# An attention and expert layer on one core: each step of the attention gets its own moment in a batch

## The chip, the cores and the metric

The kernel runs on one core of a Trainium2 chip. The metric is the device time of one execution in microseconds, as the median of several runs. A core has five engines that each run their own list of instructions in order and wait for one another by semaphores: TensorE (PE in the rows, PEld for its weight loads), VectorE (DVE), ScalarE (ACT), GpSimd (POOL) and SyncE (SP), which only issues DMAs here.

## The reference, cut to what matters

The input has 8 batches of 512 tokens, 256 wide, in fp32. Three blocks follow each other, each with a residual and a layer norm:

```python
x = layernorm(x + sliding_window_attn(x))     # 16 heads of 16, window 64, softmax over at most 64 keys
x = layernorm(x + cross_attn(x, ctx))         # 16 heads of 16, rotary q and k, all 512 keys of ctx, mask
x = layernorm(x + experts(x))                 # argmax router, 8 experts, 256 -> 704 -> 256, silu(g) * u
```

In each attention: `scores = q k^T / 4`, softmax, `out = attn v`, then a projection with `wo` (or `W_c`).

## The kernel before

The first phase does both attentions as one stream of 16 "batches": numbers 0 to 7 are the sliding-window attention of the eight batches, 8 to 15 their cross attention. The second phase is the experts; the change does not touch it.

**Steps.** A batch is cut into steps, each named by two letters, the batch and an index. All five engines walk through the same list `steps` (made by `all_steps`) and each issues its own part of every step, so the place of a step in the list is its place in the queue of every engine that takes part in it. The steps are:

- `LD` loads the transposed rows of a batch (SyncE), `LR` loads the residual rows into `y` (SyncE). `SP` (two of them) splits the loaded rows into a high and a low part on VectorE. `XT` (cross only, two) transposes the rows of the middle result, copied out by ScalarE and VectorE.
- `HQ`/`PQ` and `HK`/`PK` (four each) are the two halves of the projections to q, and to k and v, for 128 tokens: six matmuls, copied out by ScalarE. GpSimd then builds from the copy a "stack" of the high and low parts (`build_stack`, lines 391 to 448; in cross attention with the rotation).
- `FQ` and `FK` (eight each) transpose a pair of heads: four small matmuls, copied out by ScalarE into `qp` (lines 652 and 653) or by VectorE into `kp` (line 753).
- `S1` is one item of the first score pass, which only finds the maximum of each row: matmul at line 558 (cross) or two at line 564 (sliding), then the maximum on VectorE at line 782 or 789. A group of four heads has 16 items in a cross batch and 8 in a sliding one, and there are four groups.
- `MN` writes the negated maxima of a group into the q stack (VectorE, lines 799 and 801). `MA` and `MD` transpose them into `qp`; ScalarE copies `MA`, VectorE copies `MD` (lines 750 and 751).
- `S2` is one item of the second pass: scores with keys on the partitions (line 582 or 588), which now hold the maximum already, and the exponential on ScalarE (line 671). In sliding batches GpSimd masks the result with two instructions (lines 880 and 884).
- `PV` multiplies four finished items by v (line 612) into the one bank `po`; `OE` copies `po` out (ScalarE, line 677) when a group is complete; `TO` transposes that and VectorE divides by the sums (lines 758 and 761); `TP` transposes the attention output, `HO`/`OU` project it, and VectorE adds it to `y` (line 770).
- `LN` (0 to 15) are the steps of the layer norm on VectorE, each waiting for the one before; the last also makes SyncE store `y`. `RX` and `LG` (cross only) compute the router's logits from `y`.
- `NW`, `NL`, `TB` are done once: the second set of weights and the tables of the rotation.

**What limits how far the engines may drift apart.** An `S1` item waits until the maximum of the item two before it is taken (line 555), since there are two banks. An `S2` item waits until the exponential of the item two before it is done (line 579). The exponential writes into one of 8 buffers, and waits for the `PV` that used the buffer eight items ago (line 664). The kinds in `FREES` (`XT PQ PK FQ FK MA MD TO TP OU RX LG`) share three banks, in turn: a step waits until the step three turns before it has been copied out, by the engine that `FREES` names (`free_bank`, line 455).

**The order before.** `PLAN` says for a batch at which slot of which group a step stands: `(1, "FK", 0, 4)` in the first list is `FK 4` of this batch in slot 1, `(2, "SP", 1, 0)` is `SP 0` of the coming batch. A slot is one `S2` item, then one `S1` item, then the steps planned for it. The second pass runs one group behind: while group g of batch b is current, `S2` works on group g-1. `S1` runs 4 items ahead of the slots. For a neighbour of the other kind the slot number is scaled by the ratio of the lengths (`planned`, line 138).

I count slots from the start of a batch: 0 to 31 in a sliding batch (8 in a group), 0 to 63 in a cross batch (16 in a group). `S2` item i of group g of a batch then stands in slot 8(g+1)+i or 16(g+1)+i, so the last group falls into the next batch.

Of the kernel before, what the change touches and what calls it, by code (L numbers as in the profile page):

```python
# [38 lines left out]
GROUPS, GH = 4, 4  # L39
# [36 lines left out]
PLAN = (  # L76

    [
# [18 lines left out]
    ],  # L97

    [
# [21 lines left out]
    ],  # L121
)


BATCHES = 2 * BATCH


def is_cross(b):

    return b >= BATCH  # L130


# [5 lines left out]
def planned(b, g, back):  # L138

    at = b + back  # L140
    if not 0 <= at < BATCHES:
        return []
    scale = slots_in(b) / slots_in(at)
    return [(int(when * scale), kind, at, *rest) for when, kind, of, *rest in PLAN[is_cross(at)][g] if of == back]

# [1314 lines left out]
```

How the kernel before makes its waits and increments, by code:

```python
        def weight_high(act, n):  # L357
            columns, stage, landed = weight_parts[n]
            act.wait_ge(landed, 16 * (1 + n // 3))
            act.activation(w_hi[:, :, columns], stage, ACT.Copy).then_inc(w_high, 1)
# [1 line left out]
        def weight_low(dve, n):  # L362
            columns, stage, _ = weight_parts[n]
            dve.wait_ge(w_high, n + 1)
            dve.tensor_tensor(w_lo[:, :, columns], stage, w_hi[:, :, columns].bitcast(FP32),
                              ALU.subtract).then_inc(w_split, 1)
# [1 line left out]
        def wait_for(eng, semaphores, label, kind, b, *rest):  # L368
            if 0 <= b < BATCHES:
                eng.wait_ge(semaphores[kind], count[(label, kind, b, *rest)])
# [19 lines left out]
        def build_stack(eng, s, rotated):  # L391
            kind, b, t = s
            is_key = kind == "PK"
            wait_for(eng, act_took, "act_took", *s)
            stack = by_head((kx if is_key else qx)[:, b % 2])
            cross = is_cross(b)
            at = (b - BATCH) * T
            if t == 0 and cross and not is_key:
                eng.wait_ge(tables_made, 1)
            if t == 0:
                if is_key and cross:
                    eng.tensor_copy(stack[:, :, :, MASK_ROW:MASK_ROW + 2],
# [69 lines left out]
            def part(s):  # L474
# [14 lines left out]
                if kind == "XT":  # L489
                    if i == 0:
                        pe.wait_ge(x_loaded, 16 * (b - BATCH + 1))
                    for t in range(T):
# [404 lines left out]
        @block.sync  # L897
# [37 lines left out]
            for s in steps:  # L935
                part(s)
            sp.wait_ge(stored, 16 * BATCHES)
```

## Time and profile before

| what | value |
|---|---|
| time, median of 3 runs | 1552.53 us (1550.6 to 1555.78) |
| the profiled execution, its own time | 1549.36 us |
| its span, first to last instruction | 1547.6 us |
| mean granted TensorE clock | 0.943 |
| sliding batches in steady state, store to store | 51.6 to 54.5 us |
| passage from sliding to cross (store of batch 5 to store of batch 6) | 84.8 us |
| cross batches in steady state, store to store | 81.4 us (one 82.8) |
| from the last store of the attention to the end (experts) | 393.1 us |

The profile is of one execution. A batch is measured here from one issue of the store of `y` to the next; these are the moments 129.44, 181.08, 232.68 and so on. The busy time of TensorE is modelled from the starts of its instructions, so it also counts time in which an instruction only runs out.

### The profile page before, as it was taken

What the parts mean: (1) busy time and instruction counts of PE and PEld (TensorE: products, weight loads), DVE (VectorE), ACT (ScalarE), POOL (GpSimd) and SP (SyncE); (2) the same over time, 40 slices, a digit from 0 to 9 for tenths busy, and PEclk for the clock granted to TensorE, in tenths of its full rate; (3) what the DMA queues carried; (4) which work ended last, traced back from release to release, by engine and by line L of the source; (5) the groups of instructions that cost most, each with busy time, mean ns of one, the idle gap of its engine ahead of it and who ended that gap; (6) DMA issues with size and microseconds to landing.
All of it is one profiled execution on the core that took longest, in us unless ns stands there. A gap on an engine that the chain in (4) does not pass through costs nothing. (4 is left out here: it accounts for less than half of the span.)

```text
span 1547.6 us, 28504 instructions
## 1 busy us (share of the span) xinstructions
PE 1388.9 (90%) x8893; PEld 985.1 (64%) x8894; DVE 1108.9 (72%) x3397; ACT 809.4 (52%) x1597; POOL 671.2 (43%) x1178
## 2 busy tenths in 40 slices
PE   5898899889758989999999999999963999999996
PEld 4787788778646656565656655655532666666664
DVE  6789988988748787878787778787824455555554
ACT  3567666666625676767677676767630121212120
POOL 4676677667594808080716253440001132323231
PEclk9899999899868999999999999999985999999998
DMA  1101101110101010101010100000009400001010
GB/s 55 51 2 42 42 2 42 43 42 2 62 1 55 1 55 1 55 1 55 1 55 1 55 1 28 29 1 28 14 28 338 141 29 29 27 28 32 27 31 10
DMA packets 41773, 59.73 MB, mean 39 GB/s; under 512 B 3406, under 2 KB 30672, under 8 KB 41649
## 3 DMA queue, kind: packets, MB, share of 16 engines
q1 hardware_dynamic: 37904, 48.84, 9.7%
q0 software_dynamic: 3744, 9.31, 2.0%
q8 instruction: 68, 1.11, 0.3%
q14 instruction: 57, 0.46, 0.1%
HBM read 45.56 MB, written 13.50 MB: 38 GB/s over the span
## 5 line engine op out<-in xcount | busy, mean ns | idle before, releaser
L671 ACT ACTIVATE probs<-att_s 128x512 f32<-128x512 f32 (+2 forms) x768 | 407.3, 554 | 168.5 <-PE att_s L582 112.3
L782 DVE TENSOR_REDUCE row_max<-att_s 128x1 f32<-128x512 f32 x512 | 340.1, 684 | 79.2 <-PE att_s L558 76.7
L582 PE MATMUL att_s<-qp,kp 128*128 128x512 f32 x512 | 231.0, 453 | 9.9 <-ACT probs L671 4.6
L558 PE MATMUL att_s<-kp,qp 128*128 128x512 f32 x512 | 212.8, 416 | 14.6 <-DVE row_max L782 13.3
L612 PE MATMUL att_po<-probs,vx 128*17 128x512 f32 (+2 forms) x2048 | 191.0, 470 | 27.3 <-POOL probs L884 27.0
L789 DVE CUSTOM_DVE_ANT_0 att_s<-att_s,band 128x192 f32<-128x192 f32 x512 | 172.8, 380 | 50.2 <-PE att_s L564 46.8
L582 PEld LDWEIGHTS att_s<-qp,kp 128*128 128x128 f32 x512 | 96.6, 189 | 116.7 <-ACT probs L671 85.2
L652 ACT ACTIVATE qp<-att_wk 64x512 fp32r<-64x512 f32 x192 | 113.2, 590 | 77.2 <-PE att_wk L519 76.4
L880 POOL TENSOR_SCALAR_AFFINE_SELECT probs<-probs 128x256 f32<-128x256 f32 x256 | 111.0, 433 | 87.4 <-ACT probs L671 87.3
L519 PE MATMUL att_wk<-ident_r,qx 128*128 128x128 f32 x1024 | 123.8, 254 | 12.1 <-DVE kp L753 6.0
L408 POOL MEMSET qx<- 128x128 f32 x16 | 3.4, 215 | 302.6 <-ACT raw L646 302.6
L519 PEld LDWEIGHTS att_wk<-ident_r,qx 128*128 128x128 f32 x1024 | 106.3, 144 | 42.7 <-issue 20.3
L1166 ACT ACTIVATE moe_xT<-moe_x 128x256 f32<-128x256 f32 x39 | 15.0, 384 | 218.1 <-PE moe_x L1115 218.1
L564 PE MATMUL att_s<-kp,qp 128*128 128x192 f32 x512 | 114.2, 308 | 14.0 <-DVE row_max L789 10.8
L558 PEld LDWEIGHTS att_s<-kp,qp 128*128 128x128 f32 x512 | 97.9, 191 | 44.1 <-DVE row_max L782 33.6
L1354 POOL DMA_INDIRECT moe_xg<-x_dram,moe_now x39 | 41.1, 1055 | 194.1 <-DVE moe_y L1296 190.9
L1154 PE MATMUL moe_d<-moe_wd,moe_hT 128*128 x468 | 116.7, 392 | 3.7 <-issue 3.7
L884 POOL TENSOR_SCALAR_AFFINE_SELECT probs<-probs 128x256 f32<-128x256 f32 x256 | 107.5, 420 | 17.5
L653 ACT ACTIVATE qp<-att_wk 64x512 fp32r<-64x512 f32 x192 | 113.6, 592 | 2.3
L588 PE MATMUL att_s<-qp,kp 128*128 128x192 f32 (+1 forms) x512 | 111.8, 302 | 3.0 <-ACT probs L671 2.9
L1154 PEld LDWEIGHTS moe_d<-moe_wd,moe_hT 128*128 128x128 f32 x468 | 86.9, 192 | 33.3 <-issue 16.9
L1125 PE MATMUL moe_g<-moe_wg,moe_xT 128*128 x312 | 101.4, 469 | 0.5 <-ACT moe_xT L1166 0.5
(185 smaller groups left out, 2796.7 us busy)
## 6 DMA issues: line engine op xcount, KB each, us to landing
x_dram<-y SPq DMA_DIRECT2D x16, 512.0 KB, 3.3
moe_wg<-in_gate_w SPq DMA_DIRECT2D x8, 704.0 KB, 7.7
moe_wu<-in_up_w SPq DMA_DIRECT2D x8, 704.0 KB, 9.3
moe_wd<-in_down_w SPq DMA_DIRECT2D x8, 640.0 KB, 10.1
kv_raw<-in_xT SPq DMA_DIRECT2D x8, 512.0 KB, 4.6
y<-in_x SPq DMA_DIRECT2D x8, 512.0 KB, 4.2
kv_raw<-in_ctxT SPq DMA_DIRECT2D x8, 512.0 KB, 4.8
x_in<-x_dram SPq DMA_DIRECT2D x8, 512.0 KB, 5.6
```

The source lines that it names most:

```text
L519: last = pe.transpose(bank_r[:, t * P:(t + 1) * P], stacks[:, b % 2, t, i * P:(i + 1) * P], ident_r[:])
L558: last = pe.matmul(out, qp[:, h, j * P:(j + 1) * P], kp[:, h // 2, :], start=True, stop=True)
L564: last = pe.matmul(out[:, at:at + SPAN], qp[:, h, t * P:(t + 1) * P], kp[:, h // 2, keys:keys + SPAN], start=True, stop=True)
L582: last = pe.matmul(out, kp[:, h // 2, j * P:(j + 1) * P], qp[:, h, :], start=True, stop=True)
L588: last = pe.matmul(out[:, half * SPAN:half * SPAN + n], kp[:, h // 2, t * P:(t + 1) * P], qp[:, h, t * P:t * P + n], start=True, stop=True)
L612: last = pe.matmul(out, vx[:, b % 2, t, GH * g + c, :], p, start=(t == 0), stop=(t == T - 1), tile_position=(0, 32 * c), skip_group_check= ...
L652: act.activation(qp[r:64, 2 * i, :], bank[r:64, :], ACT.Copy)
L653: act.activation(qp[64 + r:P, 2 * i + 1, :], bank[64 + r:P, :], ACT.Copy)\
L671: act.activation(out, in_, ACT.Exp, scale=SCALE).then_inc(probs_ready[kind], 1)
L782: dve.reduce_max(row_max[:, g % 2, c, j:j + 1], s1[:, i % 2, :], axis=AX.X)\
L789: last = dve.tensor_tensor_reduce(out=seen, in0=seen, in1=band[:, 1 if t == 0 else 0, :], scale=1.0, scalar=MASKED, op0=ALU.add, op1=ALU.m ...
L1154: last = pe.matmul(d_ps[:, 0:D], hT[0:n, (s - 1) % 2, k, :], wd[0:n, bass.ds(e, 1), k, :], start=(k == 0), stop=(k == HC - 1))
```

## The change

`PLAN`, `planned` and `group_steps` go. In their place `AT` holds, for a sliding and for a cross batch, a moment for every step of every kind, as a number of slots from the start of the batch (negative: in the batch before; beyond the end: in the next, or the one after). `moment` turns it into a place on one line, scaling the part that lies in a neighbour by the ratio of the lengths. `S2` keeps its whole slot numbers. `S1` stands 5 items (sliding) or 9 items (cross) ahead, where it was 4, and .05 behind the whole number. `all_steps` sorts everything by place. The set of steps is the same (3022), no instruction is added or removed, and the parts that the engines do for a step are untouched.

```diff
-PLAN = (
-    [
-        [(1, "FK", 0, 4), (1, "FQ", 0, 4), (2, "SP", 1, 0), (2, "PV", -1, 2, 1), (2, "OE", -1, 2),
...
+AT = (
+    dict(
+        FK=(-5.96, -5.01, -0.7, 4.33, 8.52, 11.14, 13.37, 21.2,),
+        FQ=(-7.55, -5.59, -2.71, 0, 2.45, 2.76, 8.09, 21.01,),
+        SP=(-42.32, -29.41,),
+        PV=(13.95, 19.64, 23.94, 28.03, 31.99, 34.8, 38.11, 40.91,),
+        OE=(19.04, 28.68, 36.93, 41.49,),
+        MN=(3.61, 11.81, 18.14, 27.46,),
+        TO=(23.8, 36.91, 40.95, 42.48,),
+        MA=(5.81, 13.33, 22.12, 30.97,),
+        MD=(6.39, 13.62, 19.56, 31.12,),
+        HQ=(-25.53, -21.86, -17.88, -12.12,),
+        PQ=(-25, -21.75, -17.01, -11.16,),
+        HK=(-22.21, -19.7, -15.94, -10.62,),
+        PK=(-21.94, -19.2, -14.27, -10.54,),
+        TP=(47.56, 47.75,),
+        HO=(50.83, 51.29,),
+        OU=(50.88, 51.33,),
+        LN=(51.09, 51.73, 53.1, 54.85, 55.47, 55.93, 57.03, 57.09, 58.68, 59.34, 61.45, 62.37, 66.26, 68.16, 70.4,
+            74.41,),
+        LD=(-46.29,),
+        LR=(50.07,),
+    ),
+    dict(
+        FK=(-11.79, -7.45, -2.5, 2.4, 12.76, 14.27, 26.59, 40.91,),
+        FQ=(-14.94, -11.19, -6.15, -5.84, 5.3, 22.61, 32.49, 39.41,),
+        PV=(22.7, 28.14, 28.71, 32.73, 39.58, 39.71, 46.25, 49.13, 54.85, 59.63, 62.19, 65.07, 70.81, 74.94, 80.28,
+            80.74,),
+        OE=(33.97, 52.33, 68.34, 82.61,),
+        SP=(-63.83, -59.42,),
+        XT=(-61.42, -60.58,),
+        MN=(8.85, 22.52, 38.95, 54.24,),
+        TO=(47.79, 63.82, 72.26, 84.3,),
+        MA=(12.36, 24.34, 44.56, 60.38,),
+        MD=(15.43, 29.47, 44.72, 58.2,),
+        HQ=(-49.34, -42.31, -34.95, -24.63,),
+        PQ=(-49.16, -41.61, -33.61, -23.51,),
+        HK=(-45.58, -39.17, -30.73, -21.92,),
+        PK=(-43.99, -37.38, -28.8, -20.29,),
+        TP=(90.66, 91.91,),
+        HO=(93.49, 99.24,),
+        OU=(95.62, 101.31,),
+        LN=(96.45, 101.37, 103.34, 107.45, 109.17, 110.63, 113.04, 113.5, 114.78, 115.5, 116.1, 118.01, 118.68,
+            120.8, 122.06, 124.56,),
+        RX=(127.44, 130.3,),
+        LG=(132.43,),
+        LD=(-71.28,),
+        LR=(95.31,),
+    ),
 )
+LEAD = (5, 9)
...
+START = {-1: -float(GROUPS * slots_in(0)), 0: 0.0}
+for _b in range(BATCHES + 1):
+    START[_b + 1] = START[_b] + GROUPS * slots_in(_b)
...
+def moment(b, at):
+    n = GROUPS * slots_in(b)
+    if at < 0:
+        return START[b] + at * GROUPS * slots_in(b - 1) / n
+    if at >= n:
+        return START[b + 1] + (at - n) * GROUPS * slots_in(b + 1) / n
+    return START[b] + at
...
+            for i in range(n):
+                timed.append((moment(b, g * n + i - LEAD[cross] + 0.05), ("S1", b, g, i)))
+                timed.append(((START[b] + (g + 1) * n if g < GROUPS - 1 else START[b + 1]) + i, ("S2", b, g, i)))
...
 def all_steps():
-    steps = [s for b in range(-1, BATCHES + 1) for g in range(GROUPS) for s in group_steps(b, g)]
-    return [s for s in steps if 0 <= s[1] < BATCHES]
+    return [s for _, s in sorted(timed_steps(), key=lambda e: e[0])]
```

Written out for a sliding batch between sliding batches, the slots 19 to 21 hold before `OU 1`, `LN 0 to 3`, `HO 1`, `OE 0`, `MN 2`, `TO 0` and `HK/PK 3` (with the coming batch's and the last batch's steps meant), and after `OE 0`, `LN 0`, `HO/OU 1`, `MD 2`, `PV 0.1`, `LN 1`, `HQ/PQ 3`, `FQ 7`, `FK 7`, `LN 2`, `HK/PK 3` and `SP 0`. Slots 27 to 31 hold before `MN 3`, `LN 11 to 15`, `FQ 1`, `TO 1`, `FK 1`, `MA 3`, `MD 3`, `FQ 2`, `PV 2.0`, `FK 2`, `FK 3`, `FQ 3` and the loads, and `FK 4`, `FQ 4` follow in slot 1; after they hold `LN 9`, `MN 3`, `PV 1.1`, `OE 1`, `FQ 2`, `LN 10`, `LN 11`, `MA 3`, `MD 3`, `FK 2` and `PV 2.0`.

## Rows read from the trace of the kernel before

**Rows 1.** The page: busy us (share of the span) and instructions.

```profile
PE 1388.9 (90%) x8893; PEld 985.1 (64%) x8894; DVE 1108.9 (72%) x3397; ACT 809.4 (52%) x1597; POOL 671.2 (43%) x1178
```

**Rows 2.** Busy us by stretch, store to store; PEclk: granted clock.

```profile
core 0: us, PE busy (x) PEld busy (x) DVE busy (x) ACT busy (x) POOL busy (x), PEclk, DMA share, GB/s
...
181.08:232.68 51.60, 47.09 (x448) 41.23 (x448) 46.03 (x193) 34.24 (x74) 36.76 (x82) 0.97 0.10 32
...
287.16:338.76 51.60, 48.21 (x456) 41.89 (x448) 45.77 (x193) 34.18 (x74) 36.09 (x80) 0.93 0.10 32
...
392.08:476.84 84.76, 58.89 (x460) 49.76 (x460) 51.13 (x195) 38.53 (x80) 59.48 (x105) 0.76 0.09 29
...
717.50:798.89 81.39, 78.19 (x482) 48.80 (x481) 65.19 (x132) 57.70 (x111) 33.79 (x43) 1.00 0.09 27
```

**Rows 3.** Waits, five sliding batches (129.44 to 392.08): us, times, longest.

```profile
PE att_po L612 <- POOL probs L884: 5.7, 5, 1.2
PE att_wk L519 <- DVE qp L751: 5.7, 5, 1.3
...
PE att_s L564 <- DVE row_max L789: 4.9, 10, 1.5
PE att_wk L519 <- DVE kp L753: 4.7, 5, 1.1
...
PE att_s L564 <- ACT qp L653: 1.7, 4, 0.4
```

**Rows 4.** Timeline of TensorE, sliding: start, us, what, [idle before].

```profile
172.68 0.74 PE L612 MATMUL att_po<-probs,vx 128*17 128x192 f32 x16 [1.14 <-POOL probs L884]
```

**Rows 5.** Waits, five cross batches (636.14 to 1044.42).

```profile
DVE row_max L782 <- PE att_s L558: 49.4, 77, 1.4
...
PE att_s L558 <- DVE row_max L782: 7.7, 15, 0.9
...
PE att_s L582 <- ACT qp L653: 2.6, 5, 0.5
...
PE att_wk L519 <- ACT qp L653: 2.4, 5, 0.5
```

**Rows 6.** Timeline of TensorE, cross.

```profile
656.18 0.48 PE L582 MATMUL att_s<-qp,kp 128*128 128x512 f32 x1
656.50 0.39 PE L558 MATMUL att_s<-kp,qp 128*128 128x512 f32 x1
...
661.50 0.39 PE L582 MATMUL att_s<-qp,kp 128*128 128x512 f32 x1
661.73 0.40 PE L558 MATMUL att_s<-kp,qp 128*128 128x512 f32 x1
```

**Rows 7.** VectorE's groups, sliding: count, busy us, mean ns, idle.

```profile
L789 DVE CUSTOM_DVE_ANT_0 att_s<-att_s,band 128x192 f32<-128x192 f32 x320 | 108.0, 380 | 19.5 <-PE att_s L564 17.3
...
L753 DVE CAST kp<-att_wk 128x512 fp32r<-128x512 f32 x40 | 26.9, 683 | 0.0
L751 DVE CAST qp<-att_wk 32x512 fp32r<-32x512 f32 x20 | 13.9, 696 | 0.3
...
L809 DVE BATCH_NORM_STATS2 stats<-y 128x6 f32<-128x256 f32 x20 | 7.5, 417 | 0.2
L742 DVE TENSOR_TENSOR kv_lo<-kv_raw,kv_hi 128x512 fp32r<-128x512 f32 x10 | 7.5, 749 | 0.3
...
L770 DVE TENSOR_TENSOR y<-att_wk,y 128x512 f32<-128x512 f32 x10 | 6.9, 692 | 3.9 <-PE att_wk L471 3.5
```

**Rows 8.** Waits in the passage from sliding to cross.

```profile
PE att_po L612 <- POOL probs L884: 16.7, 3, 10.5
```

**Rows 9.** Timeline of GpSimd in the passage: stack, then masks.

```profile
425.73 0.73 POOL L433 TENSOR_TENSOR rot<-raw,cos_m 128x256 f32<-128x256 f32 x1
...
429.93 0.41 POOL L880 TENSOR_SCALAR_AFFINE_SELECT probs<-probs 128x256 f32<-128x256 f32 x1
...
430.76 0.41 POOL L880 TENSOR_SCALAR_AFFINE_SELECT probs<-probs 128x256 f32<-128x256 f32 x1
```

More of the change, by code:

```diff
@@ L59 @@
 NORM_LAST = 6 + 3 * NEWTON
-PLAN = (
-    [
[18 rows of a table removed]
-    ],
-    [
[21 rows of a table removed]
-    ],
+AT = (
[47 more added lines that the diff above has]
+    ),
 )
+LEAD = (5, 9)
 BATCHES = 2 * BATCH
@@ L135, in slots_in @@
     return GH * (T if is_cross(b) else T // 2)
[L138 to L144, printed above, removed]
-ONCE = {(1, 0, 2): [("NL", 1, 0)],
-        (4, 3, 2): [("TB", 4, 0)],
-        (BATCH - 1, 0, 1): [("NW", BATCH - 1, 0)],
-        (BATCH - 1, 0, 2): [("NW", BATCH - 1, 1), ("NL", BATCH - 1, 1)],
-        (BATCH, 2, 10): [("NW", BATCH, 2)]}
@@ L154, in group_steps @@
-def group_steps(b, g):
-    n = slots_in(b)
-    at = GROUPS * b + g
-    last, coming = divmod(at - 1, GROUPS), divmod(at + 1, GROUPS)
-    every = sorted((s for back in (0, -1, 1) for s in planned(b, g, back)), key=lambda s: s[0])
-    steps = [("LD", b + 1, 0), ("LR", b - 1, 0)] if g == 0 else []
-    for i in range(n):
-        if i < slots_in(last[0]):
-            steps.append(("S2", *last, i))
-        steps.append(("S1", b, g, i + 4) if i + 4 < n else ("S1", *coming, i + 4 - n))
-        steps += [s[1:] for s in every if s[0] == i]
-        steps += ONCE.get((b, g, i), ())
-    return steps
+START = {-1: -float(GROUPS * slots_in(0)), 0: 0.0}
@@ new lines @@
+for _b in range(BATCHES + 1):
[7 more added lines that the diff above has]
+    return START[b] + at
+ONCE = ((moment(1, 2.95), ("NL", 1, 0)), (moment(4, 26.95), ("TB", 4, 0)),
+        (moment(BATCH - 1, 1.95), ("NW", BATCH - 1, 0)), (moment(BATCH - 1, 2.95), ("NW", BATCH - 1, 1)),
+        (moment(BATCH - 1, 2.96), ("NL", BATCH - 1, 1)), (moment(BATCH, 42.95), ("NW", BATCH, 2)))
@@ new lines, in timed_steps @@
+def timed_steps():
+    timed = list(ONCE)
+    for b in range(BATCHES):
+        cross, n, items = is_cross(b), slots_in(b), slots_in(b) // GH
+        for g in range(GROUPS):
+            for i in range(n):
+                timed.append((moment(b, g * n + i - LEAD[cross] + 0.05), ("S1", b, g, i)))
+                timed.append(((START[b] + (g + 1) * n if g < GROUPS - 1 else START[b + 1]) + i, ("S2", b, g, i)))
+        for kind, moments in AT[cross].items():
+            for k, at in enumerate(moments):
+                timed.append((moment(b, at), (kind, b, *(divmod(k, items) if kind == "PV" else (k,)))))
+    return timed
@@ L170, in all_steps @@
 def all_steps():
-    steps = [s for b in range(-1, BATCHES + 1) for g in range(GROUPS) for s in group_steps(b, g)]
-    return [s for s in steps if 0 <= s[1] < BATCHES]
+    return [s for _, s in sorted(timed_steps(), key=lambda e: e[0])]
 def seen_by(t):
     return min(SPAN, SEQ - t * P)
-def exists(s):
-    return 0 <= s[1] < BATCH
 FREES = dict(XT="dve", PQ="act", PK="act", FQ="act", FK="dve", MA="act", MD="dve", TO="dve", TP="dve",
```

38 rows, old and new, of the table PLAN are left out of this document.

## Prediction

> **What bounds the kernel now.** I read the page first, then busy time by stretch, then the waits of two steady stretches, then single places in the order of time. The page [rows 1] names TensorE, but as an average. By stretch [rows 2] there are three regimes. A sliding batch of 51.60 us has TensorE busy for 47.1 and VectorE for 46.0: neither is full, and they wait for each other. A cross batch of 81.39 us has TensorE busy for 78.19, VectorE for 65.2, ScalarE for 57.7: TensorE bounds it, with 3.2 us recorded idle. The passage from sliding to cross takes 84.76 us, with TensorE busy for 58.9 of them. The experts (393.1 us) don't change.
>
> TensorE's granted clock is not the lever of the sliding part: two batches at 0.97 and 0.93 both took 51.60 us [rows 2]. In cross batches it is 1.00, the 2.4 GHz level, already.
>
> What TensorE waits for over five sliding batches [rows 3]: masks of GpSimd before `PV` 5.7 us, the copy of `MD` 5.7, the copy of `FK` 4.7 (both: a bank of the ring not yet free), row maxima 4.9, the `FQ`/`MA` copy 1.7. Per batch 1.14 + 1.14 + 0.94 + 0.98 + 0.34 = 4.5. Over five cross batches [rows 5]: row maxima 7.7, the copy into `qp` 2.6 + 2.4, per batch 1.54 + 1.0 = 2.5; 0.7 of the 3.2 is spread over small ones. VectorE waits 49.4 us for scores in the same stretch, so it is late in places, not short of time.
>
> **The change, part by part.** No instruction comes or goes, so only waits and switches count.
>
> *The mask wait.* Row 172.68 [rows 4] is `PV 1.1`: 1.14 us idle, for GpSimd. Before it stands in slot 24 and needs the mask of the item of slot 23, one slot back, with the stacks of `PQ 3` and `PK 3` (slots 18, 19) ahead in GpSimd's queue. After it stands at 28.03, five slots behind that item. The tightest `PV` of the new order is `PV 3.1` at 40.91, needing slot 39: two slots are 3.2 us, one mask is 0.83 [rows 9], and the coming `PQ 0` stands behind slot 39's item, so nothing is queued ahead. Removed: 1.14. What the late `PV` costs: it now follows the item of slot 28, whose exponential needs the buffer it frees. ScalarE waits for one `PV`, under 0.8 us by that row, and TensorE asks for this exponential only two items later. Cost 0.
>
> *The bank waits.* Both fall in slots 29 to 34, where before seven bank steps and `FK 4`, `FQ 4` stand close (`FK 1`, `MA 3`, `MD 3`, `FQ 2`, `FK 2`, `FK 3`, `FQ 3`). `MD` costs VectorE 0.68 + 0.70 and an `FK` 0.68 [rows 7], and three banks don't cover that. After, the same steps lie over slots 29 to 36. But new clumps exist: `FQ 0`, `FK 0`, `FQ 1`, `FK 1` in slots 24 to 26 and the four steps of slot 21. Between 0 and all 2.08 goes; I take half, 1.04, since a clump is made for each one that goes. *Row maxima* (0.98): 0, since VectorE's load only moves (below). *The qp copy* (0.34): `MA` stands at least two slots ahead of its first reader either way; half, 0.17.
>
> *Switches.* Visits of TensorE to other work between items: 27 before and 30 after in a sliding batch, 44 and 46 in a cross one, counted in the two orders. A visit costs more than its matmuls: the first-pass matmul starts 0.32 us behind the second-pass one after a visit and 0.23 without [rows 6]. That is 0.09 each: 0.3 and 0.2 per batch lost.
>
> Sliding: 1.14 + 1.04 + 0.17 - 0.3 = 2.05 per batch, for seven batches 14.4.
>
> *Cross.* `MA 2` stood in slot 46 for a reader in slot 48, and stands at 44.56 now; `MA 3` shared a slot with `MD 3` and `FQ 3` (slot 62), and stands at 60.38 with the slot to itself. I take the whole qp wait, 1.0. Of the row maxima, two places hold nearly all. One is `SP 0` and `SP 1` together in slot 6: two copies and two subtractions on VectorE (0.69 or more each subtraction [rows 7]), ahead of the next maximum; they stand in slots 0 and 4 now. The other is slot 12, with `MN 0`, `TO 2` behind two `XT`; `XT` moves to slots 2 and 3, `MN` to slot 8. Half to all goes, but `FK 4` comes to slot 12 and `MD 0` to slot 15; I take 0.77, half. The five further items of lead (9 for 4) buy time between the last maximum of a group and `MN`, not more banks, so they are counted in these waits only. Less switches: 1.0 + 0.77 - 0.2 = 1.6 per batch, times eight 12.6.
>
> *The loads.* SyncE keeps its order: the store of `LN 15`, then `LD`, then `LR`. In sliding batches `LN 15` moves from slot 60 to 74.41, `LR` of the next batch waits for its store, and `OU 0` of the next batch stands at 82.88. That leaves 8.5 slots, 13.6 us, for two transfers of 3 to 6 us. Hidden; with that cover gone it would cost the remainder of one load. `LD` is far ahead. `SP 0` now stands right behind `PK 3` of the batch before in VectorE's queue and must wait for it. In front of it VectorE has a maximum and `FK 7`, about as long as TensorE's six matmuls of `PK 3`. Cost 0 to 1 us per sliding batch, taken as 0 because VectorE is the later one there.
>
> *The passage.* GpSimd has eight stacks of 4.2 us and masks of 0.83 [rows 9], and TensorE stood 16.7 us before `PV` for it [rows 8]. The stacks are strung over slots 7 to 21 where it was 7 to 18, but `FQ 0` of the cross batch follows three slots behind instead of seven. GpSimd's sum is unchanged: I take 0, between -6 and +6.
>
> *Start and end.* Same steps in nearly the same order: 0, within 3.
>
> **The sum.** 14.4 + 12.6 = 27.0. The profiled execution's own time is 1549.4 us (span 1547.6, 1.8 around it): 1549.4 - 27.0 = 1522.4. The median of the runs lies 3.1 above that execution, so 1525.5.
>
> **The rivals.**
>
> *A, nearly all idle goes and more.* Recorded: 4.5 x 7 + 3.2 x 8 = 57; the short waits inside records come on top. For it: both orders have the same load, and TensorE's and VectorE's work of a sliding batch are 5 us under its length. Against: two score banks and three ring banks remain, so every clump costs something. About 50 us net: 1502.
> The Trainium skill (Perfetto Trace Analysis, Identifying the Most-Contended Engine) says that matmul busy time is no measure of how near TensorE is to its limit. The trace agrees in part: matmul records of 0.39 to 0.48 us start 0.23 apart [rows 6]. By that rule more than the 3.2 us per cross batch could go, which speaks for A.
>
> *B, the waits only move.* Each clump dissolved is replaced by one elsewhere, and the passage grows by as much as the mask wait saves: 1552 within 5. For it: peaks per slot are no lower. Against: `PV 1.1` has a single cause, and it goes.
>
> *C, slower: VectorE's clump in slots 19 to 21.* It holds now three items, `OU 1`, `LN 0` and `LN 1`, `MD 2`, `FK 7` and `SP 0`: 3 x 0.68 + 0.69 + 4 x 0.42 + 1.38 + 0.68 + at least 0.75 = 7.2 us [rows 7], in three slots worth 4.8. Before: three items, `OU 1`, the two `LN`, `MN` and `TO`, some 5.5. With only two items between TensorE and VectorE the excess turns into TensorE's wait, 1.7 us more; slots 8 to 13 (`FK 4`, `TO 2`, `TO 3`, `LN 15`, `FK 5`, `MN 1`, `FK 6`, `MD 1`) add up to 2 more. If neither is won back in the light slots 22 to 27, and the bank waits stay too, a sliding batch loses 3.7, less the 1.3 of mask and qp waits, plus 0.3 of switches: 2.7, 19 in seven; with nothing gained in cross, 1571. It decides from where VectorE is the later engine through the whole batch. Against: VectorE waited in every part of a sliding batch.
>
> **How the numbers follow.** The forecast (1511 to 1540) 0.58, A 0.16, B 0.12, C 0.14. The range reaches into A and takes in B: 1502 to 1553. A measurement of this kernel can tell about 0.3% (4.7 us) from no change. Faster by over that: 0.58 + 0.16 + a third of B = 0.78; within: 0.08; slower: 0.14.
>
> **What would show it.** Sliding store to store about 49.5 us, cross 79.8, passage 80 to 90. In the waits: no `PV` waiting for GpSimd in steady sliding batches; the `MD` and `FK` copies at half; no wait for the qp copy in cross batches. If row maxima become TensorE's largest sliding wait, near 3 us per batch, C is at work. I am wrong if cross batches stay at 81.4, if the passage passes 95, or if VectorE's wait before `kv_hi` behind `PK 3` appears in every batch.

## The result, and the profile after

The changed kernel takes **1451.6 us** (median of 4 runs, 1451.5 to 1452.06); the kernel before, on the same chip, 1553.22 (1550.6 to 1555.78). The ratio is 0.9346, 95% interval 0.933 to 0.9363: 101.6 us faster. The forecast was a gain of 27 us, to 1525.5, with a range from 1502 to 1553. The direction was right, and the gain was nearly four times what was forecast.

The page of the changed kernel, busy us (share of the span) and instructions, beside [rows 1]:

```profile
span 1449.9 us, 28504 instructions
...
PE 1338.2 (92%) x8893; PEld 972.4 (67%) x8894; DVE 1122.2 (77%) x3397; ACT 817.5 (56%) x1597; POOL 669.7 (46%) x1178
```

The count of instructions is the same, yet TensorE's *busy* time fell by 50.7 us (1388.9 before). VectorE's and ScalarE's rose a little, GpSimd's stayed. So half of what the kernel gained had been counted as work of TensorE.

I measure batches here from the first second-pass item of one to that of the next (stores move against the items in the new order).

| stretch | before, us | after, us | gained |
|---|---|---|---|
| start, to the first item | 45.2 | 41.4 | 3.8 |
| sliding batches 0 to 6 | 371.2 | 332.0 | 39.2 |
| batch 7 (passage) | 84.8 | 75.9 | 8.9 |
| cross batches 8 to 15 | 637.0 | 591.9 | 45.1 |
| last item to the end | 409.3 | 408.7 | 0.6 |

Steady sliding batches went from 51.6 to 46.6 us, steady cross batches from 81.4 to 75.5. The stretches of the changed kernel, beside [rows 2] (a sliding batch, the batch with the rotation's tables, the passage, a cross batch):

```profile
core 0: us, PE busy (x) PEld busy (x) DVE busy (x) ACT busy (x) POOL busy (x), PEclk, DMA share, GB/s
129.70:176.30 46.60, 45.03 (x450) 39.40 (x450) 45.47 (x193) 34.95 (x75) 36.81 (x81) 1.00 0.11 35
...
222.90:274.60 51.70, 46.71 (x450) 41.03 (x449) 49.20 (x212) 34.80 (x74) 37.04 (x81) 0.93 0.10 32
...
373.40:449.30 75.90, 57.91 (x461) 46.35 (x460) 56.34 (x172) 35.41 (x75) 58.95 (x107) 0.86 0.10 36
676.50:752.10 75.60, 74.83 (x484) 49.90 (x482) 67.58 (x132) 58.58 (x111) 33.89 (x44) 1.00 0.09 29
```

In a sliding batch VectorE is now busy for 45.5 of 46.6 us: it has become the bound there, where before (46.0 of 51.6) neither engine was full. A cross batch has 0.8 us of recorded TensorE idle, where it had 3.2, but the larger part of the 5.9 us came out of the busy column: 78.2 to 74.8.

What TensorE still waits for, three sliding batches (83.3 to 222.9), then three cross batches (601 to 827.6), then the passage. Columns: us in total, times, longest.

```profile
PE att_s L565 <- DVE row_max L790: 3.0, 6, 0.6
...
PEld att_s L583 <- ACT probs L672: 22.9, 33, 0.9
...
PEld att_s L559 <- DVE row_max L783: 4.5, 12, 1.0
...
PE att_s L559 <- DVE row_max L783: 2.3, 6, 0.5
...
PE att_po L613 <- POOL probs L885: 8.0, 3, 5.3
...
PE att_wk L520 <- POOL qx L448: 2.5, 1, 2.5
PE att_wk L520 <- POOL kx L448: 2.5, 1, 2.5
```

Against [rows 3], [rows 5] and [rows 8]: in steady sliding batches the waits for masks and for the `MD` and `FK` banks are gone. The row maxima stand at 1.0 us a batch, as in the average of [rows 3]; but that average takes in the batch with the tables, and two steady batches of before (146.3 to 249.5) have only half of it:

```profile
PE att_s L564 <- DVE row_max L789: 1.0, 2, 0.5
```

In the cross batches the waits for the `qp` copies are gone. In the passage the wait for masks halved, 16.7 to 8.0, and two waits for GpSimd's stacks came in, 5.0 together.

The rows named PEld are waits of the weight load, which stands ahead of its matmul in TensorE's queue. Here are the same of the kernel before, three cross batches (664.5 to 910):

```profile
PEld att_s L582 <- ACT probs L671: 29.3, 48, 0.9
PEld att_s L558 <- DVE row_max L782: 11.5, 18, 1.3
...
PE att_s L558 <- DVE row_max L782: 4.7, 9, 0.9
```

The forecast was made from the PE rows alone. The weight loads waited 13.6 us a batch for these two engines before and 9.1 after. That isn't a loss by itself, since a load may wait beside a running matmul, but it is where the hidden part shows. The timeline of TensorE in the kernel before shows how a wait hides (start, us, what, idle before):

```profile
706.37 0.39 PE L582 MATMUL att_s<-qp,kp 128*128 128x512 f32 x1
706.60 0.40 PE L558 MATMUL att_s<-kp,qp 128*128 128x512 f32 x1
706.99 0.50 PE L582 MATMUL att_s<-qp,kp 128*128 128x512 f32 x1
707.47 0.50 PE L558 MATMUL att_s<-kp,qp 128*128 128x512 f32 x1
...
733.92 0.40 PE L582 MATMUL att_s<-qp,kp 128*128 128x512 f32 x1
735.19 0.50 PE L558 MATMUL att_s<-kp,qp 128*128 128x512 f32 x1 [0.88 <-DVE row_max L782]
```

Score matmuls that nothing holds up start 0.23 us apart (706.37, 706.60), but each record lasts 0.39 or more. So when the next ones start 0.39 and 0.48 later, TensorE has lost 0.16 and 0.25 us and no idle is recorded. The last pair is 1.27 apart: 1.04 lost, 0.88 recorded. Over one cross batch, the starts of neighbouring score matmuls lie in sum 5.65 us beyond 0.23 plus recorded idle before the change (664.5 to 745.9), and 3.75 us after (676.5 to 752.1). Not all of such a sum is waiting, since the 0.09 us of a visit [rows 6] is in it too. The difference, 1.9, is the part of the 3.4 us of busy time that this measure finds; the rest isn't placed.

### The profile page after: what moved, and what is told of

Its sections match the earlier page's. It is cut to its first block and busy times, and to the rows that moved or that the text cites. A ratio compares the mean times of both kernels' runs of the same rounds, so it can differ in the third digit from the quotient of the medians.

```text
span 1449.9 us, 28504 instructions
## 1 busy us (share of the span) xinstructions
PE 1338.2 (92%) x8893; PEld 972.4 (67%) x8894; DVE 1122.2 (77%) x3397; ACT 817.5 (56%) x1597; POOL 669.7 (46%) x1178
## 5 line engine op out<-in xcount | busy, mean ns | idle before, releaser
L783 DVE TENSOR_REDUCE row_max<-att_s 128x1 f32<-128x512 f32 x512 | 337.9, 685 | 49.9 <-PE att_s L559 47.1
L583 PE MATMUL att_s<-qp,kp 128*128 128x512 f32 x512 | 226.6, 444 | 2.1 <-ACT probs L672 1.8
L559 PE MATMUL att_s<-kp,qp 128*128 128x512 f32 x512 | 209.5, 409 | 11.4 <-DVE row_max L783 10.7
L613 PE MATMUL att_po<-probs,vx 128*17 128x512 f32 (+2 forms) x2048 | 183.7, 463 | 8.0 <-POOL probs L885 8.0
L881 POOL TENSOR_SCALAR_AFFINE_SELECT probs<-probs 128x256 f32<-128x256 f32 x256 | 107.8, 421 | 57.6 <-ACT probs L672 57.2
L653 ACT ACTIVATE qp<-att_wk 64x512 fp32r<-64x512 f32 (+1 forms) x192 | 113.1, 589 | 33.9 <-PE att_wk L520 30.2
L1355 POOL DMA_INDIRECT moe_xg<-x_dram,moe_now x39 | 41.1, 1055 | 194.1 <-DVE moe_y L1297 190.9
L565 PE MATMUL att_s<-kp,qp 128*128 128x192 f32 x512 | 111.0, 301 | 12.8 <-DVE row_max L790 11.3
L885 POOL TENSOR_SCALAR_AFFINE_SELECT probs<-probs 128x256 f32<-128x256 f32 x256 | 107.1, 418 | 17.5
L654 ACT ACTIVATE qp<-att_wk 64x512 fp32r<-64x512 f32 (+1 forms) x192 | 113.7, 592 | 2.3
L589 PE MATMUL att_s<-qp,kp 128*128 128x192 f32 (+1 forms) x512 | 104.1, 286 | 2.1 <-ACT probs L672 1.9
```

The lines of the kernel that those rows point to most:

```text
L559: last = pe.matmul(out, qp[:, h, j * P:(j + 1) * P], kp[:, h // 2, :], start=True, stop=True)
L565: last = pe.matmul(out[:, at:at + SPAN], qp[:, h, t * P:(t + 1) * P], kp[:, h // 2, keys:keys + SPAN], start=True, stop=True)
L583: last = pe.matmul(out, kp[:, h // 2, j * P:(j + 1) * P], qp[:, h, :], start=True, stop=True)
L613: last = pe.matmul(out, vx[:, b % 2, t, GH * g + c, :], p, start=(t == 0), stop=(t == T - 1), tile_position=(0, 32 * c), skip_group_check= ...
L653: act.activation(qp[r:64, 2 * i, :], bank[r:64, :], ACT.Copy)
L654: act.activation(qp[64 + r:P, 2 * i + 1, :], bank[64 + r:P, :], ACT.Copy)\
```

## The experiments

The ratio is to the kernel before on the same chip, with its 95% interval. "Sliding" and "cross" are steady batches in the profiled execution.

| kernel | median, us | ratio (interval) | sliding | cross |
|---|---|---|---|---|
| before | 1553.22 | 1 | 51.6 | 81.4 |
| changed | 1451.6 | 0.9346 (0.933 to 0.9363) | 46.6 | 75.5 |
| e1 new order in sliding only | 1510.07 | 0.9727 (0.9691 to 0.9762) | 46.6 | 82 |
| e2 new order in cross only | 1501.72 | 0.9681 (0.9647 to 0.9716) | 51.0 | 75.6 |
| e3 new leads only | 1552.33 | 1.001 (0.9988 to 1.0031) | 52 | 82 |
| e4 leads and `MN MA MD` | 1573.52 | 1.0126 (1.0082 to 1.0169) | 53 | 84 |
| a1 leads and projections | 1567.32 | 1.0087 (1.0056 to 1.0118) | 55 | 80.9 |
| u1 projections old | 1497.92 | 0.9653 (0.9623 to 0.9684) | 49.2 | 78.5 |
| u2 `PV OE TO` old | 1582.14 | 1.0196 (1.0162 to 1.023) | 54 | 85.4 |
| u4 tail old | 1520.32 | 0.9784 (0.9748 to 0.9821) | 51.2 | 81.7 |
| u6 halves together | 1455.36 | 0.9379 (0.9347 to 0.941) | 45.9 | 76.6 |
| k `TO` old | 1493.4 | 0.9614 (0.9588 to 0.964) | 49.2 | 78.3 |
| k `PV` old | 1544.15 | 0.9935 (0.9913 to 0.9956) | 52.9 | 81.3 |
| b before with new `PV OE TO` | 1581.26 | 1.0178 (1.0151 to 1.0204) | 54.7 | 84.6 |
| l1 before, light cross | 1518.5 | 0.9792 (0.9761 to 0.9824) | 51.6 | 77.7 or 79.2 |
| l2 changed, light cross | 1426.36 | 0.92 (0.917 to 0.923) | 46.6 | 73.4 |
| v1 tables early | 1447.69 | 0.9332 (0.9309 to 0.9355) | 46.6 | 75.6 |
| v4 searched order | 1451.24 | 0.934 (0.9319 to 0.9362) | 47.0 | 75.3 |

The old order can be written as moments too, so every mixture of the two is a kernel that differs only in `AT` and `LEAD`.

**Which kind of batch.** e1 and e2 take the new moments and lead for one kind of batch and the old ones for the other:

```diff
-AT = (new_sliding, new_cross); LEAD = (5, 9)
+AT = (new_sliding, old_cross); LEAD = (5, 4)    # e1
+AT = (old_sliding, new_cross); LEAD = (4, 9)    # e2
```

> The sliding batches in the new order with a lead of 5, the cross batches in the order of before with a lead of 4 (only LR of the cross batches keeps its new place). The whole change took 101.6 us off: by the starts of the second pass 39 in sliding batches 0 to 6, 9 in the passage, 45 in cross batches, 4 at the start. Theory P (the order acts batch by batch, the two parts are independent): about 50 us faster than before, 1503, with cross batches at 81.4 us as before. Rival Q (the two orders help each other across the passage, or the gain of the cross part comes from the lead alone): the passage loses what the sliding part gains, 1515 or more.

> The sliding batches as before with a lead of 4, the cross batches in the new order with a lead of 9. Theory P: 45 us faster than before plus or minus the passage, 1503 to 1512, cross batches at 75.5 us, sliding ones at 51.6. Together with the first kernel the two gains add up to 101 within 8. Rival Q: they add up to clearly less or more.

Against the kernel before on their own chip (1551.14) they gained 41.1 and 49.4 us, 90.5 together, against 101.6 for the whole. e1 came out 7 us slower than theory P had it and e2 1 us faster than its range. The steady batches are additive. More than half of the missing 11 us, 6.0, is the passage, which lasted 84.8 before, 82.6 in e1, 84.1 in e2 and 75.9 with both. The shorter start belongs to the sliding order (41.3 in e1, 45.6 in e2).

**The leads, and parts brought alone to the old order.**

```diff
-LEAD = (4, 4)
+LEAD = (5, 9)                                   # e3
+LEAD = (5, 9), and MN, MA, MD at new moments    # e4
+LEAD = (5, 9), and PQ, PK, SP, XT, LD at new moments, HQ and HK just ahead of PQ and PK   # a1
```

> The order of before for every step, only the first score pass runs 5 and 9 items ahead instead of 4. Theory R (the place of the other steps matters, the lead by itself buys nothing as MN, MA and MD stay where they were): within 5 us of before, 1548 to 1558. Rival L (the lead frees TensorE from waiting for row maxima, 1.0 and 1.5 us per batch and more inside the records): 15 to 40 us faster, 1513 to 1538.

> As the kernel with the lead alone, and MN, MA and MD at their new places, so the lead is used: the maxima come to the second pass earlier. Theory R: the wait for the qp copy (1.0 us per cross batch, 0.34 per sliding one) goes and part of the MD bank wait, 8 to 18 us faster than before, 1535 to 1545. Rival L: most of the gain, 40 to 80 us, 1473 to 1513.

> The order of before with the leads of 5 and 9, and only HQ, PQ, HK, PK, SP, XT and LD at their new places (both halves of a projection directly behind each other). Theory E: 51.1 for 52.5 in a sliding batch and 83.8 for 88.3 in a cross one: 30 to 46 us faster than before, 1505 to 1523. Rival W: 3 to 8 us faster, 1543 to 1550.

The lead alone gives nothing in the old order; what it gives in the new one, no run shows. With the maxima's steps the kernel is 22 us slower than before, with the projections 13 us slower. For e4 and a1 both theories had expected a gain, so both fell. In three cross batches of e4 (664 to 912) TensorE waits 6.6 us for row maxima and 4.7 for exponentials, where the kernel before (664.5 to 910) has 4.7 and 0.5: the score items wait longer than before.

**Parts put back in the new order.**

```diff
 AT = new, LEAD = (5, 9)
+HQ, PQ, HK, PK, SP, XT, LD at old moments       # u1
+PV, OE, TO at old moments                       # u2
+TP, HO, OU, LN, RX, LG, LR at old moments       # u4
```

> The new order with the steps HQ, PQ, HK, PK, SP, XT and LD back at their old places, in sliding and cross batches. Theory E (what counts is how evenly each engine's work lies over the slots; adding up per stretch of four slots the work of the engine that has most gives 83.5 us for a cross batch of the new order, 88.3 of the old, and 87.1 of this one; 49.8, 52.5 and 50.8 for a sliding one): 28 to 40 us slower than the new kernel, 1480 to 1492. Rival W (the gain is made of the single waits that the prediction named; of these only SP and XT are among the steps put back): 3 to 8 us slower, 1455 to 1460.

> The new order with PV, OE and TO back at their old places. Theory E: the sums hardly move (50.4 for 49.8 in a sliding batch, 82.7 for 83.5 in a cross one), so within 6 us of the new kernel, 1446 to 1458. Rival W: the wait of PV for the masks returns (1.14 us per sliding batch) and what hangs on it, 8 to 20 us slower, 1460 to 1472.

> The new order with TP, HO, OU, LN, RX, LG and LR back at their old places. Theory E: 51.1 for 49.8 in a sliding batch and 85.2 for 83.5 in a cross one, 15 to 25 us slower, 1467 to 1477. Rival W: none of these was a named wait, within 4 us, 1448 to 1456.

They cost 46, 130 and 69 us over the changed kernel: 245 in sum for a change that gained 102. Each cost is beyond what either theory had. So theory E, that the gain is an even load over the slots and each part holds its share, fell, and rival W, that it is the waits that the prediction named, fell too.

**Halves together.** In the new order `HQ` stands up to 1.0 slot before its `PQ`, elsewhere between items. This puts each first half just ahead of its second, as a test of the waits for a bank, which a first half already claims:

```diff
-HQ=(-25.53, -21.86, -17.88, -12.12)
+HQ=(-25.01, -21.76, -17.02, -11.17)             # sliding; HK and the cross lists alike
```

> The changed kernel, but each query and key projection's two halves stand directly behind each other again (HQ just ahead of PQ, HK just ahead of PK), everything else as changed. If the wait for a free bank at the second half was a large part of what the old order lost, sliding-window batches grow by 1 us each (they have 8 half projections, and before lost 7.1 us in three batches at them) and cross-attention batches by about 1 us: total 1460 to 1468 us. Theory E2 (the gain is the order as a whole, so that the bank of the first half is free anyway with the new places): 0 to 1 us a batch, total 1452 to 1458 us.

Sliding batches got 0.7 us shorter, cross batches 1.0 longer, 3.8 us in all. The splitting of projections is a small part of the gain.

**How much is TensorE's own work.** In cross batches the exponential and the row maximum touch half of their columns, so these two kernels leave out part of the computation; the orders stay. The work doesn't halve by it: over a batch of the old order the exponentials take 24.1 us where they took 36.5, the row maxima 26.6 where they took 42.6.

```diff
-out, in_ = probs[:, slot, :], s2[:, i % 2, :]
+w = SEQ if turn_of[s] < BATCH * 32 + RING_P else SEQ // 2
+out, in_ = probs[:, slot, 0:w], s2[:, i % 2, 0:w]
...
-dve.reduce_max(row_max[...], s1[:, i % 2, :], axis=AX.X)
+dve.reduce_max(row_max[...], s1[:, i % 2, 0:SEQ // 2], axis=AX.X)
```

> The kernel before, with its own order, but in the cross-attention batches the exponential works on 256 of 512 columns and the row maximum on 256 of 512 keys (that part of the computation is left out; the matrix products are all there). Theory H (hidden waits): of the 81.4 us of a cross-attention batch some 8 are TensorE waiting for ScalarE's exponential or VectorE's maximum, most of it inside intervals that the trace records as busy matmuls; its own work is about 72 to 74 us. With both engines' per-item work cut to about half, the batch comes down to 73 to 75.5 us, seven or eight batches by 6 to 8 us each: total 1490 to 1505 us. Rival N (the recorded idle is all there is): TensorE is busy for 78.2 of 81.4 us and can't go below 78.2, total not below 1527 us.

> The changed kernel with the same two cuts in the cross-attention batches (exponential over 256 of 512 columns, maximum over 256 of 512 keys; part of the computation is left out). Theory H: the new order has already taken most of the hidden waits, so its batches go only from 75.5 to 73 to 74 us, and they meet those of the lightened kernel before to within 1.5 us a batch: total 1430 to 1440 us. Rival N (the new order makes TensorE's own work shorter, by weight loads that hide better or a steadier clock): 75.5 stays within 0.5 us, and lightened before stays 3 us or more a batch above it.

Two cross batches of the old order with light work, which take two lengths in turn, then one of the new order with it:

```profile
651.80:729.60 77.80, 76.47 (x482) 48.65 (x482) 49.73 (x131) 46.41 (x110) 33.85 (x44) 1.00 0.09 28
729.60:808.70 79.10, 77.78 (x482) 49.73 (x481) 49.92 (x131) 46.46 (x110) 33.79 (x44) 0.98 0.09 28
```

```profile
663.70:737.10 73.40, 73.40 (x483) 49.92 (x482) 52.34 (x132) 46.89 (x111) 33.90 (x44) 1.00 0.09 30
```

The new order with light work runs its batch in 73.40 us with no idle recorded. The matmuls are the same as before, so TensorE's work in a cross batch can be done in 73.4, not only in the 78.2 of the busy column. The changed kernel at 75.5 is within 2.1 of it, the kernel before was 8.0 above.

That waits hide in the busy column is shown with the order held fixed: only the other engines' work changed, and TensorE's busy time went from 78.2 to 76.5 in the old order (both at a granted clock of 1.00) and from 74.8 to 73.4 in the new one. The expectation for l1 missed on both sides, at 1518.5 us: I had put nearly all hidden waits down to the length of ScalarE's and VectorE's work, and the old order kept 77.7 with that work light, in every second batch 79.2. So of its 8.0 us a batch 3.7 went with the lighter work (2.2 in the longer ones). The other 4.3 aren't accounted for one by one. In the weight loads the waits for exponentials and maxima still stand, 9.3 us a batch where it was 13.6 (two batches, 651.8 to 808.7):

```profile
PEld att_s L582 <- ACT probs L672: 14.9, 22, 0.9
...
PEld att_s L558 <- DVE row_max L783: 3.7, 8, 0.7
```

Beside them are waits for `qp` copies (a batch: 0.9 us of TensorE idle, 1.6 of its weight loads). l2's batch came as expected (73 to 74), its total 3.6 us below the range, and it didn't meet the batch of l1 within 1.5 us. The rival on record for it, that the new order also makes TensorE's own work shorter, had expected such a distance of 3 us or more, and isn't excluded for these 4.3 us; its other half, that 75.5 stays, fell.

**One kind of step.** The strangest result was u2, so I took it apart, and brought the same kinds to the old order.

```diff
-TO=(23.8, 36.91, 40.95, 42.48) ... TO=(47.79, 63.82, 72.26, 84.3)
+TO=(20.14, 28.1, 37.14, 45.14) ... TO=(40.1, 54.1, 76.14, 89.1)   # k TO old
+PV at the old moments, TO new                                      # k PV old
+old order and LEAD = (4, 4), with new PV, OE, TO                   # b
```

> The changed kernel with one kind of step back at the moments that it had before: TO, the transposes of the finished sums (4 steps a batch, some 2 us of TensorE, the same in either place). Theory F (follow every claim of a bank or ring place through the order): at the old moments the claim of TO falls so that in a cross-attention batch a key-projection half asks for a bank that ScalarE is still emptying (about 2 us), two more score items come too close to their exponential (1 us), and in a sliding batch TO itself waits 2 us for the sums: sliding 48.7 to 50, cross 76.5 to 79, total 1480 to 1500 us. Rival E (the gain is in even load): this kind is 2 of 73 us of work, moved by 3 to 5 slots: 0 to 1 us a batch, total 1452 to 1462 us.

> The changed kernel with the value products (PV) alone back at the moments that they had before. The products of TensorE are the same. Theory F: score items again meet the exponential and the maximum too early (3.4 and 2.7 us a cross-attention batch, against 1.8 and 0.2), in a sliding batch value products wait 2 us for GpSimd's mask: sliding 50.7 to 52.5, cross 79 to 81.5, total 1525 to 1550 us. Rival E: 1460 to 1475 us.

> The kernel before with the value products, the copies of their sums and the transposes behind them (PV, OE, TO) at the new moments, all else as before. If the new moments of these steps are good by themselves (rival G: putting them back cost 130 us, so bringing them brings most of that), total 1450 to 1520 us. Theory F (no kind of step has a good place of its own; only a whole order fits the rings of banks): slower than before, sliding 52 to 54, cross 84 to 87 us, total 1570 to 1600 us.

`TO`, four steps of a batch (16 matmuls, 2.4 us of TensorE in the rows), cost 42 us when put back. `PV` alone cost 93. And the same kinds that cost 130 us when old in the new order cost 28 when new in the old one. No kind has a good place by itself.

The timeline of `TO` old shows one cause exactly, and the row of the waits under it (three batches, 628.4 to 863.4) has it once in each cross batch:

```profile
716.07 1.09 ACT L669 ACTIVATE probs<-att_s 128x512 f32<-128x512 f32 x2 [0.22 <-PE att_s L580]
...
716.56 0.46 PE L517 MATMUL att_wk<-ident_r,qx 128*128 128x128 f32 x4
...
717.18 0.59 ACT L650 ACTIVATE qp<-att_wk 32x512 fp32r<-32x512 f32 x1
717.78 0.59 ACT L651 ACTIVATE qp<-att_wk 32x512 fp32r<-32x512 f32 x1
...
718.42 0.50 PE L467 MATMUL att_wk<-w_hi,kv_hi 128*128 128x512 f32 x1 [1.40 <-ACT qp L651]
```

```profile
PE att_wk L467 <- ACT qp L651: 4.2, 3, 1.4
```

`HK 1` claims the bank of the step three turns ahead of `PK 1`. In the new order the turns are `TO 3`, `PQ 1`, `FQ 5`, `MA 1`, `FK 6`, `PK 1`, and the bank is that of `FQ 5`, long copied out. With `TO 3` at its old moment they are `PQ 1`, `FQ 5`, `MA 1`, `TO 3`, `FK 6`, `PK 1`, and it is that of `MA 1`, which ScalarE only begins to copy at 717.18, behind a pair of exponentials. One small step has shifted the ring for those behind it: 1.4 us, half of the 2.8 that the batch lost. The other half isn't traced. u2 has the same turns and the same wait, at 2.3 us, of the 9.9 that its cross batch lost. The sliding batches of `TO` old lost 2.6 us each. There TensorE waits for banks and sums that `TO` itself touches (three batches, 134.2 to 287.4; one of them is that with the tables):

```profile
PE att_wk L517 <- DVE att L759: 5.0, 6, 0.9
PE att_wk L522 <- ACT sums L675: 3.4, 6, 0.9
```

The trace of `PV` old has other rows, three cross batches (663.1 to 906.9), and under them its timeline of TensorE:

```profile
PE att_s L580 <- ACT probs L669: 5.1, 9, 0.9
PE att_s L580 <- DVE qp L749: 1.5, 3, 0.5
PE att_s L556 <- DVE row_max L780: 1.4, 6, 0.2
```

```profile
747.23 1.05 PE L610 MATMUL att_po<-probs,vx 128*17 128x512 f32 x8
...
749.01 0.39 PE L580 MATMUL att_s<-qp,kp 128*128 128x512 f32 x1
749.24 0.40 PE L556 MATMUL att_s<-kp,qp 128*128 128x512 f32 x1
749.47 0.39 PE L580 MATMUL att_s<-qp,kp 128*128 128x512 f32 x1
```

TensorE waits for the exponential of the item two before. Where nothing stands between them, two second-pass items follow each other in 0.46 us, and ScalarE needs 0.55 for each (1.09 for two in the timeline above). My reading is that a `PV` of 1.05 us is work that TensorE does while ScalarE and VectorE catch up, and that the new order puts it where no other step does this; the rows fit it but no run isolates it. The totals fit theory F, which follows each claim of a bank through the order (1493.4 in 1480 to 1500, 1544.15 in 1525 to 1550, 1581.26 in 1570 to 1600); two sliding batches were longer than it said, 52.9 and 54.7. Its single terms fit less well: for `PV` old it had 3.4 and 2.7 us a cross batch of score items too early for the exponential and the maximum, and the rows above have 1.7 and 0.5.

**Tables early.** The batch with the rotation's tables stood out above, 51.7 us against 46.6. v1 moves two single steps of VectorE to the start:

```diff
-ONCE = ((moment(1, 2.95), ("NL", 1, 0)), (moment(4, 26.95), ("TB", 4, 0)),
+ONCE = ((moment(0, -44), ("NL", 1, 0)), (moment(0, -12), ("TB", 4, 0)),
```

> The changed kernel with two of VectorE's single steps moved: the reading of the second set of tables (TB), which stands in batch 4, and the load of the norm's first weights, which stands in batch 1, both go into the start, ahead of batch 0's items. Theory: batch 4 is 5.1 us longer than its neighbours (51.7 against 46.6) because about 3 us of extra VectorE work stand in a stretch where VectorE is busy for 45.5 of 46.6 us; at the start VectorE has gaps: batch 4 comes down to 47 to 49 us, the start grows by 0 to 2 us, total 2 to 5 us below the changed kernel, about 1447 to 1450 us. Rival: the start is VectorE's too, and what leaves batch 4 comes back ahead of batch 0: total 1451 to 1453 us.

The same batch in v1, and four-microsecond stretches of the changed kernel in it:

```profile
224.30:270.90 46.60, 45.02 (x450) 39.41 (x450) 45.47 (x193) 34.97 (x75) 36.80 (x81) 1.00 0.12 36
```

```profile
250.00:254.00 4.00, 3.43 (x31) 3.15 (x32) 3.96 (x24) 3.52 (x8) 3.45 (x10) 1.00 0.02 6
254.00:258.00 4.00, 1.75 (x24) 1.23 (x24) 3.97 (x23) 2.15 (x5) 2.86 (x7) 0.95 0.01 2
258.00:262.00 4.00, 2.37 (x14) 2.40 (x15) 3.33 (x20) 1.14 (x2) 0.00 (x0) 0.50 0.00 0
262.00:266.00 4.00, 4.00 (x40) 3.37 (x40) 3.29 (x12) 2.63 (x7) 1.62 (x4) 0.70 0.00 0
```

The batch is at 46.6 as its neighbours and the start grew by 1.2 us. v1 takes 1447.69 us (1445.44 to 1448.0), 3.9 below the changed kernel's median. The runs of the two don't overlap; they were taken on different occasions, with the same median of the kernel before (1553.22), and 3.9 us is a small difference for that, so the 5.1 us of the batch itself are the firmer finding. It is the fastest version measured that computes everything.

**A searched order.** v4 has the tables early and moments moved by up to some slots, chosen by walking orders through their waits with the durations of the rows, for instance:

```diff
-MD=(6.39, 13.62, 19.56, 31.12)
+MD=(5.89, 14.12, 19.56, 29.62)
-PK=(-43.99, -37.38, -28.8, -20.29)
+PK=(-44.49, -37.88, -28.8, -19.79)
...
```

> The changed kernel with the tables early (as the kernel v1 had it) and with moments shifted by up to some slots, found by walking many orders through their waits with the durations of the trace. Theory F: the walk puts the sliding batches 0.5 us and the cross-attention batches 0.8 us below the changed kernel's and the whole 10 us below the kernel with the tables early; about half of that should hold on the chip: 1432 to 1444 us. Rival: the changed kernel is within the noise of what order can bring (cross batches are at 75.5 against 73.4 of TensorE's own work): 1445 to 1450 us.

It missed, also the rival's range: 1451.24, 3.6 above v1, which has the tables early too. Steady cross batches came to 75.3, but sliding ones to 47.0 and the passage to 79.0 (76.2 in v1). The account by waits sorted three orders above that are 37 us and more apart; it didn't find the last few microseconds.

## Why the prediction was wrong in size, step by step

The stretches of the two profiled executions add up to 97.6 us gained, 70.6 more than the sum of 27.0. Of these 70.6 the cross batches hold 32.5, sliding batches 0 to 6 hold 24.8, the passage 8.9, the start 3.8 and the end 0.6.

*The cap on a cross batch: the step that failed.* "TensorE bounds it, with 3.2 us recorded idle", says the prediction, and the sum shared out those 3.2. The batch lost 5.9: 2.4 of recorded idle and the rest, 3.4 to 3.5, of "busy". l2 shows the same matmuls in 73.4. I had read the right rows for it (0.39 us records that start 0.23 apart, [rows 6]; the record of 0.48 has its follower 0.32 later) and used them only to price a switch. Rival A had this mechanism, with a chance of 0.16.
The Trainium skill (Perfetto Trace Analysis, Identifying the Most-Contended Engine) says that matmul busy time is no measure of how near TensorE is to its limit. The trace agrees with it: a cross batch's busy time fell from 78.2 to 74.8 us at a granted clock of 1.00 in both, and that of the kernel by 50.7 with 8893 instructions before and after.

*The sliding batch.* Forecast 2.05, measured 5.0: recorded idle went from 4.5 to 1.6, busy from 47.1 to 45.0. Term by term: the mask wait, 1.14, went wholly (right). The bank waits, taken at half of 2.08, went wholly; "a clump is made for each one that goes" was wrong. Row maxima were taken at 0; against two steady batches of before they grew from 0.5 to 1.0, and are now TensorE's largest wait there, as rival C had it, but far from its 3 us. The `qp` wait, of which I had taken half of 0.34, went wholly. The rest, 2.1, came out of the busy column. That may be hidden waits, as in cross, or the granted clock, which went from 0.97 to 1.00; no run parts them.

*Switches.* A loss of 0.3 and 0.2 per batch was charged for 3 and 2 more visits. No run isolates it; the batches give no sign of a loss.

*`qp` and row maxima in cross.* The `qp` waits, 1.0, went wholly (right). Row maxima recorded before a first-pass matmul went from 1.6 to 0.8 a batch, where I had taken half of 1.54. The number fits by luck: all three waits of before went (0.88, 0.47 and 0.21 us in the batch 664.5 to 745.9), and two new ones came at other items (0.51 and 0.26 in the batch 676.5 to 752.1).

*The lead.* Counted at nothing by itself: e3 confirms it for the old order, 1.001.

*The passage*, 0 within 6 and 80 to 90 us long, was -8.9 and 75.9. The wait for masks gave 8.7 (16.7 to 8.0), but 5.0 of waits for stacks came in beside it, TensorE's busy time fell by 2.5 (60.45 to 57.91; before: 416.4 to 501.3) and the granted clock rose from 0.78 to 0.86; how these add up is open. I had summed GpSimd's work, which didn't change (59.5 us before, 59.0 after), and not asked how early in its queue the masks come. e1 and e2 show that it needs both orders.

*Start*, 0 within 3, was -3.8, also outside; why isn't traced. *The loads* and `SP 0` behind `PK 3`: no such wait among the rows of the steady batches (right).

*Rivals.* C's clump of VectorE didn't turn into a wait, though VectorE is fuller than C supposed (45.5 of 46.6). B fell. A had the mechanism of the cross batches and half the size, about 50 us.

*The clock.* "Not the lever of the sliding part" is open. Two batches of before with a granted clock of 0.97 and 0.93 took the same 51.6, but the changed kernel's steady sliding batches hold 1.00, and no run parts what the clock gave from what the waits gave.

*The sum over single waits.* A longer error than any term: each wait was priced as if its place alone decided. Parts put back cost 245 us in sum, parts brought cost instead of gaining. What u1, u2, u4, a1 and e4 lost isn't traced wait by wait; only for `TO` was the place found, for half of the loss of a cross batch.

## What to carry to other kernels

Cap what a reordering can give not by an engine's recorded idle but by its work without waits: take the spacing of the starts where nothing holds them, or run the same matmuls with the other engines' work made light. Where banks are handed out in turn by place in one list, moving a step changes the owner of the bank for each step behind it, so price an order by following every claim, as far as that goes (it missed v4), and don't expect parts of a good order to be worth their share. When TensorE is no longer late, look for the single step on the next full engine that costs more than its own time.

## What the runs showed of the hardware that I had not expected

Extra work on a full engine cost more than its length. The tables added 3.7 us to VectorE's busy time of that batch (49.2 against 45.5), and the batch grew by 5.1. TensorE was busy for 1.75 and 2.37 of two 4 us stretches, and its granted clock was 0.50 (the level of 1.2 GHz, where 1.00 is 2.4) in the second of them and 0.70 in the stretch behind. No run parts what the clock cost from what the waits cost. In the kernel before something alike stands in the steady sliding batches, for instance:

```profile
178.00:182.00 4.00, 2.89 (x36) 2.21 (x35) 3.93 (x15) 2.68 (x6) 2.69 (x7) 1.00 0.02 5
182.00:186.00 4.00, 2.72 (x23) 2.58 (x22) 3.90 (x14) 2.12 (x4) 0.81 (x2) 0.85 0.91 281
186.00:190.00 4.00, 4.00 (x38) 3.50 (x37) 3.51 (x16) 3.27 (x8) 1.58 (x4) 0.72 0.32 111
```

And in l1 two neighbouring batches of the same instructions took 77.8 us at a granted clock of 1.00 and 79.1 at 0.98; in the kernel before it was 81.4 at 1.00 and 82.7 at 0.98.
